# Masked keys on ScalarE, group scores as pair sums on GpSimd, routing weights turned in the attention part

## The chip, the core and the metric

The kernel runs on one core of one Trainium2 chip. The metric is the device time of one launch, in microseconds. TensorE multiplies matrices, VectorE, ScalarE and GpSimd do the elementwise work, and SyncE issues most DMAs. Every engine works through its own queue in program order and waits on semaphores. An instruction that waits therefore holds up everything that is behind it in its queue.

## The reference

Four residual blocks run on x of 4096 tokens by 128 features: (A) a mixture of experts, routed by a context; (B) a mixture of 32 experts with group-limited routing and one shared expert; (C) attention with 16 heads in sequences of 64; (D) an FFN with ternary weights. The part that the change touches is the routing of B:

```
logits = h @ gate_w.T                     # 32 experts, 8 groups of 4
scores = sigmoid(logits)
sc = scores + gate_bias
group_scores = top_k(sc.reshape(-1, 8, 4), 2)[0].sum(-1)   # the two best of each four, added
gidx = top_k(group_scores, 4)[1]          # four groups stay
masked = where(group kept, sc, 0)
tki = top_k(masked, 8)[1]                 # eight experts
tkw = scores[tki] / (scores[tki].sum() + 1e-20) * 2.5
routed = sum_e silu(h @ w_gate[e]) * (h @ w_up[e]) * combine[e] @ w_down[e]
```

and, of C, `scores = Q K^T / sqrt(8)` for each head of eight features.

## The kernel before

Block A runs first, over 39 tiles of 256 rows. Then comes a software pipeline over eight chunks of 512 tokens. In iteration i, chunk B = i is in the experts of block B, chunk C = i - 1 and D = i - 2 are in attention and E = i - 3 is in the end of the FFN. There are eleven iterations. Each has 17 slots e (sixteen pairs of routed experts and the shared expert), and after them an attention part, in which the scores, their exponentials and the weighted sums of chunk C are made together with the last down projections.

In a slot TensorE does `gate_up(B, e)` (three matmuls for the gate into one bank, three for the up into another) and `down(B, e - 3)`. ScalarE does `silu`, VectorE multiplies it by the up result (`pair`, into `b_su`), and GpSimd multiplies that by the routing weights of the two experts (`weigh_pair`, into `b_act`). `gate_up(n)` waits before its up matmuls for `pair(n - 2)`. The weights come through DRAM: `comb_T` transposes `b_comb` on TensorE, `comb_copy` copies it on ScalarE, SyncE stores it (`store_comb`), and `load_spread` loads one row per expert, broadcast over 64 partitions, into a ring of four.

All other work is put into slots by the table `S`, which each engine's loop reads. It holds the slot of every step; steps of different engines stand in different slots on purpose. What comes after the loop over the slots is written out by hand. In the kernel before:

- the routing of the next chunk B + 1: `route` (TensorE) and `score` (ScalarE, the tanh) in slot 12, `route_groups` on VectorE in slot 12, `route_mask` and `route_top` on VectorE in slot 13, `comb_T` on TensorE and `comb_copy` on ScalarE in slot 15. `route_groups` finds the sum of the two best of four with seven minima, maxima and adds;
- `key_mask` on VectorE in slots 11 to 14. It writes the keys (high and low halves, 2 x 512 columns) four times, each time with one head of four left; `scores(C, 0)` in slot 16 waits for all four;
- eight `gather`s for chunk B + 2 on GpSimd, one a slot from slot 8 on, ahead of that slot's `weigh_pair`. For chunk 1 they stand ahead of the loop;
- `weighted(D, 2)` and `weighted(D, 3)` on TensorE in slot 1, `values` in slot 8, `o_T` in slot 4.

```
S = dict(..., weighted=(1, 1), ..., masks=11, ..., v_dve=8, ..., o_T=4, ...,
         route=12, score=12, groups=12, mask=13, top=13, comb_T=15, comb_copy=15, gather=8)
```

Line numbers are those of the profile. `ps_misc` is the bank of `route`, `comb_T`, the values and `weighted(C, 0)`; `cbuf` holds the masked keys; `w` is a name for memory that the attention probabilities and the FFN's activations share; `stage` holds the broadcast weights and the gathered rows.

## Time and profile before

| | us |
|---|---|
| median of three runs | 845.99 |
| lowest, highest | 845.45, 849.64 |
| profiled execution, its own time | 849.74 |
| its span | 847.9 |
| TensorE busy in the span | 664.3 |
| VectorE busy | 528.7 |
| ScalarE busy | 430.6 |
| GpSimd busy | 459.5 |

The mean granted clock of TensorE over the span is 0.918 of full speed. Block A ends at about 211 us; the pipeline over the chunks fills the rest. A middle iteration takes about 71.5 us: the transposes of `b_comb` start at 399.66, 471.11 and 542.63 us. The last chunk leaves the experts at about 754 us, and what follows has attention and FFN alone.

Matmul records overlap, since matmuls are pipelined: in the experts a 512-column matmul starts every 0.215 us, and its record is 0.38 us long. A wait is therefore read from the idle time in brackets behind a row, not from the busy share.

Some durations of the pipeline that the text uses: a `gate_up` is six such matmuls, 1.3 us, and a `down` takes 0.88 us, so that a slot with nothing else lasts 2.17 us. `silu` is 0.6 us and 0.5 where the next instruction follows at once, a product of VectorE 0.69 and 0.6 likewise, `D_lo` the same; a tanh of 128 columns takes 0.28 us. The transposes of `comb_T` take 0.6 us by their records, 0.45 from start to start.

### The profile page before, as it was taken

The numbers are of one execution on the slowest core, as the hardware profiler recorded it, in microseconds if no ns is written. First come the engines' busy times: TensorE is split into PE (matmuls) and PEld (weight loads), VectorE is DVE, ScalarE is ACT, GpSimd is POOL, SyncE is SP. The second block draws the span as 40 slices with busy tenths as digits, with TensorE's granted clock in tenths as the row PEclk, the third lists the DMA queues.
The fourth block names the chain that finished last, engine by engine and source line by source line (L and its number), as shares of the span: only waits on it lengthen the run. The fifth ranks groups of instructions, "written<-read, shape, count | busy, mean of one in ns | idle before, by whom it ended". The sixth has DMA issues, their size and how long they took to land. (4 is left out here: it accounts for less than half of the span.)

```text
span 847.9 us, 18860 instructions
## 1 busy us (share of the span) xinstructions
PE 664.3 (78%) x6780; PEld 492.6 (58%) x6780; DVE 528.7 (62%) x1222; ACT 430.6 (51%) x774; POOL 459.5 (54%) x433
## 2 busy tenths in 40 slices
PE   6046898997069797996999799689789979996853
PEld 6035777776037465674676467467566756765552
DVE  3994876866044648767558667766865765564531
ACT  2654765664124262562664385276257456455533
POOL 3538886660549597177089259619717716614022
PEclk9999999999569998999899899899989999997555
DMA  8521544352124332122123213303312311300000
GB/s 301 183 60 53 156 120 144 82 74 47 42 88 135 84 127 74 51 94 84 55 78 114 63 49 96 100 15 109 85 57 75 102 53 51 126 2 14 2 12 13
DMA packets 52810, 69.33 MB, mean 82 GB/s; under 512 B 9360, under 2 KB 30352, under 8 KB 51824
## 3 DMA queue, kind: packets, MB, share of 16 engines
q1 hardware_dynamic: 48176, 58.81, 21.8%
q0 software_dynamic: 4544, 9.32, 5.4%
q8 instruction: 57, 0.93, 0.5%
q14 instruction: 33, 0.27, 0.1%
HBM read 58.26 MB, written 9.83 MB: 80 GB/s over the span
## 5 line engine op out<-in xcount | busy, mean ns | idle before, releaser
L652 POOL TENSOR_TENSOR b_act<-b_su,stage 128x512 f32<-128x512 f32 x128 | 163.9, 1288 | 179.2 <-DVE b_su L1375 167.7
L1684 PEld LDWEIGHTS ps_out<-wdn,b_act 128*128 128x128 f32 x1088 | 145.0, 197 | 26.9 <-POOL b_act L652 6.9
L1684 PE MATMUL ps_out<-wdn,b_act 128*128 128x128 f32 x1088 | 149.5, 282 | 2.9 <-POOL b_act L652 2.5
L902 ACT ACTIVATE b_silu<-ps 128x512 f32<-128x512 f32 x136 | 80.9, 595 | 133.0 <-PE ps L1524 110.8
L1375 DVE TENSOR_TENSOR b_su<-ps,b_silu 128x512 f32<-128x512 f32 x128 | 88.0, 689 | 89.7 <-ACT b_silu L902 51.0
L679 POOL DMA_INDIRECT a_rows<-x_rows,slot_token x78 | 96.8, 1242 | 43.4 <-issue 19.1
L701 POOL DMA_INDIRECT stage<-y_slots,idx_u x64 | 62.8, 981 | 35.3 <-DMA y_slots<-a_y 23.4
L862 ACT ACTIVATE a_r<-ps,b1T 128x256 f32<-128x256 f32 x156 | 61.3, 476 | 22.4 <-PE ps L1524 17.1
L1522 PE MATMUL ps<-B_hi,wgu_u 128*128 128x512 f16 x136 | 53.9, 396 | 9.1 <-DVE b_su L1375 9.1
L1522 PE MATMUL ps<-w,stage 128*128 x312 | 55.5, 219 | 6.1 <-DVE stage L1243 5.8
L1414 DVE TENSOR_REDUCE c_max<-ps 128x16 f32<-128x1024 f32 x32 | 39.1, 1222 | 28.7 <-PE ps L1738 28.7
L732 POOL TENSOR_TENSOR w<-w 128x512 f16<-128x512 f32 x32 | 36.2, 1155 | 36.8 <-ACT w L947 36.8
L1523 PE MATMUL ps<-w,stage 128*128 x312 | 54.3, 219 | 0.0
L1524 PE MATMUL ps<-w,stage 128*128 x312 | 54.3, 219 | 0.0
L1522 PE MATMUL ps<-B_hi,wgu_g 128*128 128x512 f16 x136 | 53.9, 397 | 0.0
L1523 PE MATMUL ps<-B_lo,wgu_u 128*128 128x512 f16 x136 | 53.8, 396 | 0.0
L1524 PE MATMUL ps<-B_hi,wgu_g 128*128 128x512 f16 x136 | 53.8, 396 | 0.0
L1523 PE MATMUL ps<-B_lo,wgu_g 128*128 128x512 f16 x136 | 53.8, 396 | 0.0
L1524 PE MATMUL ps<-B_hi,wgu_u 128*128 128x512 f16 x136 | 53.5, 393 | 0.0
L1241 DVE CAST stage<-a_r 128x1024 f16<-128x1024 f32 x39 | 27.9, 715 | 40.1 <-ACT a_r L862 39.8
L1745 PE MATMUL ps<-ident,w 128*128 128x128 f32 x256 | 37.8, 294 | 18.4 <-ACT w L924 18.4
L1522 PE MATMUL ps<-a_xT,w 128*128 128x256 f16 x156 | 43.4, 278 | 8.4 <-issue 7.8
(293 smaller groups left out, 1617.9 us busy)
## 6 DMA issues: line engine op xcount, KB each, us to landing
stage<-comb_rows SPq DMA_DIRECT2D x256, 128.0 KB, 2.9
y_slots<-a_y SPq DMA_DIRECT2D x39, 128.0 KB, 2.0
stage<-a_w SPq DMA_DIRECT2D x2, 1024.0 KB, 11.3
x_rows<-a_rows SPq DMA_DIRECT2D x8, 256.0 KB, 2.3
cxC_f<-ctxT SPq DMA_DIRECT2D x8, 256.0 KB, 3.8
out<-a_r SPq DMA_DIRECT2D x8, 256.0 KB, 3.0
a_rows<-x_rows,slot_token POOLq DMA_INDIRECT x78
a_r<-ctxT SPq DMA_DIRECT2D x1, 1024.0 KB, 5.7
```

Of the source, the lines that this page charges most:

```text
L652: pool.tensor_tensor(b_act[:, n % RING, :], b_su[:, q % RING, :], b_sp[:, q % RING, :], ALU.mult)\
L679: pool.indirect_dma_start(a_rows[:, k % 4, h, :], None, x_rows, at)\
L701: pool.indirect_dma_start(a_yg[:, k, j, :], None, y_slots, at).then_inc(a_gathered, 16)
L862: act.activation(a_r[:, k % 2, f, :], h_bank(k, f), ACT.Relu, bias=b1T[:, bass.ds(expert * FC + f, 1)], scale=1.0 / WSCALE)\
L902: act.activation(b_silu[:, n % 2, :], g_bank(n), ACT.Silu, scale=1.0 / WSCALE)\
L1375: TT(b_su[:, q % RING, :], u_bank(n), b_silu[:, n % 2, :], ALU.mult).then_inc(b_u_used, 1)
L1414: chain(dve.tensor_reduce(top, s, AX.X, ALU.max))
L1522: pe.matmul(out, w[0], x[0], start=start, stop=False, skip_group_check=shared)
L1523: pe.matmul(out, w[0], x[1], start=False, stop=False, skip_group_check=shared)
L1524: return pe.matmul(out, w[1], x[0], start=False, stop=stop, skip_group_check=shared)
L1684: last = pe.matmul(ps_out[:, t], b_act[:, n % RING, t], wdn[:, e * P:(e + 1) * P], start=(e == 0 and j == 0), stop=(e == NP - 1), skip_gro ...
L1745: last = pe.transpose(SC[p][:, h // 4, (h % 4) * P:(h % 4 + 1) * P], c_p[:, p % 2, h * P:(h + 1) * P], ident[:, :])
```

## The change

Six things are different.

1. `key_mask` goes from VectorE to ScalarE, in the same slots 11 to 14, as four activations with a scale per partition. It stands there behind that slot's `silu`.
2. `route_groups` goes to GpSimd. The sum of the two best of four is the largest of the six sums of two: two adds build these six, and one `tensor_reduce` on VectorE, in front of `route_mask`, takes the maximum. The sigmoid's scale and offset become a second activation behind the tanh, on ScalarE. For chunk 0 `route_groups` stands behind the eight gathers for chunk 1.
3. `route_top` moves from slot 13 to slot 15.
4. `comb_T` moves out of slot 15 to a place behind `scores(C, 2)` in the attention part, ahead of `probs_T(C, 0)`; `comb_copy` moves behind `exps(C, 1)`. For chunk 0 both stay.
5. The eight gathers are issued behind the last `weigh_pair` of the iteration.
6. Slots: `weighted(D, 3)` 1 to 2, `values` on VectorE 8 to 7, `o_T` 4 to 3, `rstd_D` 7 to 8, `D_hi` 11 to 13.

```diff
+            def route_groups(c):                                  # GpSimd
+                TT = pool.tensor_tensor
+                pool.wait_ge(b_score_ready, c + 1)
+                at_least(pool, b_comb_ready, c)
+                step(TT(b_scb[:, :, :, :].rearrange("p (j g) a b -> p j (g a b)", j=JT), b_sc[:, :, :],
+                        gbias_bc[:, :].unsqueeze(1).to_broadcast([P, JT, E32]), ALU.add))
+                quad = [P, G4, 2, 2]
+                step(TT(b_pairs[:, :, 0:2], b_scb[:, :, :, 0], b_scb[:, :, :, 1], ALU.add))
+                TT(b_pairs[:, :, 2:6].rearrange("p g (a b) -> p g a b", a=2),
+                   b_scb[:, :, 0, :].unsqueeze(3).to_broadcast(quad),
+                   b_scb[:, :, 1, :].unsqueeze(2).to_broadcast(quad), ALU.add).then_inc(b_groups_ready, 1)
...
                 act.activation(b_th[:, :], m("route")[:, 0:JT * E32], ACT.Tanh, scale=0.5 / WSCALE)\
+                   .then_inc(b_tanh_ready, 1)
+                act.wait_ge(b_tanh_ready, c + 1)
+                act.activation(b_sc[:, :, :].rearrange("p j e -> p (j e)"), b_th[:, :], ACT.Copy, bias=0.5, scale=0.5)\
                    .then_inc(b_score_ready, 1)
...
+            def key_mask(c, r):                                   # ScalarE
+                if r == 0:
+                    act.wait_ge(c_k_ready, c + 1)
+                    act.wait_ge(c_kl_ready, c + 1)
+                    at_least(act, c_s_ready, BP * c)
+                act.activation(c_km[:, :, r, :], c_khl[:, :, :], ACT.Copy, scale=headmask[:, r:r + 1])\
+                   .then_inc(c_km_ready, 1)
...
             def route_mask(c):                                    # VectorE
+                dve.wait_ge(b_groups_ready, c + 1)
+                chain(dve.tensor_reduce(b_gs[:, :, :].rearrange("p j g -> p (j g)"), b_pairs[:, :, :], AX.X, ALU.max))
+                chain.sync()
...
-                TS(c_km[:, :, r, :], c_khl[:, :, :], headmask[:, r:r + 1], None, ALU.mult).then_inc(c_km_ready, 1)
```

VectorE, slots 11 to 14 of a middle iteration, before: 1375 is `pair`, 1395 `key_mask`, 1312 to 1328 `route_groups`, from 1334 on `route_mask`.

```order
L1375 TENSOR_TENSOR b_su<-ps,b_silu 128x512
L1395 TENSOR_SCALAR cbuf<-c_khl,headmask 128x2x512
L1312 TENSOR_SCALAR b_sc<-b_th 128x128
L1315 TENSOR_TENSOR b_scb<-b_sc,gbias_bc 128x128
L1319 TENSOR_TENSOR b_mx<-b_scb 128x64
L1320 TENSOR_TENSOR b_mn<-b_scb 128x64
L1322 TENSOR_TENSOR b_t<-b_mx 128x32
L1323 TENSOR_TENSOR b_t<-b_mx 128x32
L1324 TENSOR_TENSOR b_t<-b_mn 128x32
L1326 TENSOR_TENSOR b_t<-b_t 128x32
L1328 TENSOR_TENSOR b_gs<-b_t 128x32
L1375 TENSOR_TENSOR b_su<-ps,b_silu 128x512
```

The same queue in the changed kernel, from the products of slots 11 to 13 (1382 is `pair` now) to `route_top`.

```order
L1382 TENSOR_TENSOR b_su<-ps,b_silu 128x512 x3
L1338 TENSOR_REDUCE b_gs<-b_pairs 128x32
L1341 MAX b_g<-b_gs 128x8 x4
L1343 COPY b_g<-b_g 128x4x4
L1346 MATCH_REPLACE b_gm<-b_g,b_gs 128x8 x4
L1349 SCALAR_TENSOR_TENSOR b_masked<-b_gm,b_scb 128x128
L1382 TENSOR_TENSOR b_su<-ps,b_silu 128x512
L1107 TENSOR_TENSOR D_lo<-ps,D_hi 128x512
L1382 TENSOR_TENSOR b_su<-ps,b_silu 128x512
L1357 MAX b_m<-b_masked 128x8 x4
```

The masks and nine of the small operations are gone from between the products, one reduce has come, and two products now stand between the mask and the top eight.

TensorE, slots 15 and 16 of a middle iteration, before: 1684 is `down`, 1653 `comb_T`, 1738 `scores(C, 0)`.

```order
L1684 MATMUL ps_out<-wdn,b_act 128x128 x4
L1653 MATMUL ps_misc<-ident,b_comb 32x128 x4
L1738 MATMUL ps<-cbuf,c_qh 64x256 x8
L1738 MATMUL ps<-cbuf,c_ql 64x256 x4
L1522 MATMUL ps<-B_hi,wgu_g 128x512
```

TensorE in the attention part of the changed kernel: 1678 is the last `down`, 1732 `scores`, 1647 `comb_T`, 1739 `probs_T`, 1759 `weighted`.

```order
L1678 MATMUL ps_out<-wdn,b_act 128x128 x4
L1732 MATMUL ps<-cbuf,c_qh 64x256 x8
L1732 MATMUL ps<-cbuf,c_ql 64x256 x4
L1647 MATMUL ps_misc<-ident,b_comb 32x128 x4
L1739 MATMUL ps<-ident,w 128x128 x16
L1732 MATMUL ps<-cbuf,c_qh 64x256 x8
L1732 MATMUL ps<-cbuf,c_ql 64x256 x4
L1759 MATMUL ps_misc<-cbuf,w 64x18 x16
```

The four transposes have gone from ahead of the first scores to behind the third.

GpSimd from slot 11 to the next iteration in the changed kernel: 664 is `weigh_pair`, 650 to 654 `route_groups`, 713 `gather`, 639 and 642 the next `rstd`.

```order
L664 TENSOR_TENSOR b_act<-b_su,stage 128x512 x3
L650 TENSOR_TENSOR b_scb<-b_sc,gbias_bc 128x128
L653 TENSOR_TENSOR b_pairs<-b_scb 128x32x2
L654 TENSOR_TENSOR b_pairs<-b_scb 128x32x4
L664 TENSOR_TENSOR b_act<-b_su,stage 128x512 x4
L713 DMA stage<-y_slots,idx_u 128x128 x8
L664 TENSOR_TENSOR b_act<-b_su,stage 128x512
L639 TENSOR_TENSOR C_rstd<-C_var_eps,half_pow 128x4
```

Before, the same stretch alternates one gather and one product.

```order
L701 DMA stage<-y_slots,idx_u 128x128
L652 TENSOR_TENSOR b_act<-b_su,stage 128x512
L701 DMA stage<-y_slots,idx_u 128x128
L652 TENSOR_TENSOR b_act<-b_su,stage 128x512
L701 DMA stage<-y_slots,idx_u 128x128
L652 TENSOR_TENSOR b_act<-b_su,stage 128x512 x2
L640 TENSOR_TENSOR C_rstd<-C_var_eps,half_pow 128x4
```

All eight gathers now stand together behind the last product of the chunk, and the three adds in front of the product of slot 12.

## Rows read from the trace of the kernel before

**Rows 1.** The page: busy time, share of the span and instructions of each engine.

```profile
PE 664.3 (78%) x6780; PEld 492.6 (58%) x6780; DVE 528.7 (62%) x1222; ACT 430.6 (51%) x774; POOL 459.5 (54%) x433
```

**Rows 2.** Waits, whole run: who waited for whom: us in total, times, longest.

```profile
PE ps_misc L1653 <- DVE b_comb L1365: 27.8, 8, 4.2
...
PE ps L1738 <- DVE cbuf L1395: 10.4, 6, 2.0
...
PE ps L1522 <- DVE b_su L1375: 9.1, 6, 1.6
```

**Rows 3.** Timeline of TensorE: start, us, instruction, [idle before <- releaser].

```profile
465.81 0.39 PE L1522 MATMUL ps<-B_hi,wgu_u 128*128 128x512 f16 x1 [1.64 <-DVE b_su L1375]
...
471.11 0.60 PE L1653 MATMUL ps_misc<-ident,b_comb 128*32 128x128 f32 x4 [3.59 <-DVE b_comb L1365]
473.40 0.64 PE L1738 MATMUL ps<-cbuf,c_qh 32*64 32x256 f16 x8 [1.69 <-DVE cbuf L1395]
...
474.19 0.61 PE L1522 MATMUL ps<-B_hi,wgu_g 128*128 128x512 f16 x1
...
479.35 0.39 PE L1798 MATMUL ps_misc<-D_hi,wt 128*128 128x512 f16 x1
...
487.88 1.09 PE L1745 MATMUL ps<-ident,w 128*128 128x128 f32 x8 [1.14 <-ACT w L924]
...
498.90 1.11 PE L1765 MATMUL ps_out<-cbuf,w 128*64 128x18 f32 x32 [0.43 <-ACT w L929]
```

**Rows 4.** Windows: stretch, length, busy PE, PEld, DVE, ACT, POOL, granted clock, DMA, GB/s.

```profile
464.00:482.00 18.00, 11.07 (x70) 6.70 (x69) 12.50 (x42) 4.91 (x7) 7.60 (x7) 0.81 0.30 88
...
676.00:697.00 21.00, 16.57 (x156) 10.96 (x154) 14.56 (x44) 9.00 (x12) 3.96 (x3) 0.92 0.17 54
...
100.00:200.00 100.00, 90.61 (x1147) 77.27 (x1145) 73.42 (x105) 64.12 (x149) 64.53 (x54) 1.00 0.45 103
```

**Rows 5.** Timeline of VectorE, routing of chunk 0, then of a middle chunk.

```profile
238.85 0.19 DVE L1328 TENSOR_TENSOR b_gs<-b_t 128x32 f32<-128x32 f32 x1
...
460.66 1.74 DVE L1319 TENSOR_TENSOR b_mx<-b_scb 128x64 f32<-128x64 f32 x1
...
463.00 1.80 DVE L1326 TENSOR_TENSOR b_t<-b_t 128x32 f32<-128x32 f32 x1
...
465.67 0.47 DVE L1395 TENSOR_SCALAR cbuf<-c_khl,headmask 128x1024 f16<-128x1024 f16 x1
...
466.46 0.84 DVE L1336 COPY b_g<-b_g 128x16 f32<-128x16 f32 x1
...
470.68 0.29 DVE L1365 TENSOR_TENSOR b_comb<-b_ws,b_wrec 128x128 f32<-128x128 f32 x1
```

**Rows 6.** Timelines of VectorE and TensorE, iteration 6, which has no gathers.

```profile
674.84 0.23 DVE L1319 TENSOR_TENSOR b_mx<-b_scb 128x64 f32<-128x64 f32 x1
...
682.16 0.60 PE L1653 MATMUL ps_misc<-ident,b_comb 128*32 128x128 f32 x4 [2.23 <-DVE b_comb L1365]
```

**Rows 7.** Timeline of GpSimd: start of the pipeline, then a middle iteration.

```profile
240.76 0.95 POOL L701 DMA_INDIRECT stage<-y_slots,idx_u  x1 [0.30 <-issue]
250.43 2.48 POOL L652 TENSOR_TENSOR b_act<-b_su,stage 128x512 f32<-128x512 f32 x2 [8.72 <-DMA stage<-comb_rows]
...
497.70 1.28 POOL L652 TENSOR_TENSOR b_act<-b_su,stage 128x512 f32<-128x512 f32 x1 [22.35 <-DVE b_su L1375]
...
500.29 0.20 POOL L643 TENSOR_TENSOR C_offset<-C_neg_mean,C_rstd 128x4 f32<-128x4 f32 x1
```

**Rows 8.** Timeline of ScalarE: `comb_copy` of chunk 0, a 1024-column copy in fp16.

```profile
244.58 0.59 ACT L895 ACTIVATE b_cT<-ps_misc 32x512 f32<-32x512 f32 x1 [5.55 <-PE ps_misc L1653]
...
499.64 1.06 ACT L947 ACTIVATE w<-w 128x1024 f16<-128x1024 f32 x1
```

**Rows 9.** Timelines of GpSimd (`key_lo`) and TensorE (first scores), iteration 8.

```profile
782.65 1.15 POOL L721 TENSOR_TENSOR c_khl<-c_k,c_khl 128x512 f16<-128x512 f32 x1
...
787.57 0.64 PE L1738 MATMUL ps<-cbuf,c_qh 32*64 32x256 f16 x8 [1.96 <-DVE cbuf L1395]
```

More of the change, by code:

```diff
@@ L434, in xchunk @@
             return x_sb[:, bass.ds(c * JT, JT), :]
-        S = dict(scores0=16, probs_T3=0, weighted=(1, 1), heads_norm=(1, 1), norm_C=0, rstd_C=1,
+        S = dict(scores0=16, probs_T3=0, weighted=(1, 2), heads_norm=(1, 1), norm_C=0, rstd_C=1,
                  normalise_C=2, T_C=3, C_hi=3, C_lo=3, q_pe=5, q_act=6, q_lo=7, ctx_hi=0, ctx_lo=1, k_pe=6,
-                 k_act=8, k_lo=9, masks=11, v_pe=8, v_dve=8, gelu_hi=0, gelu_lo=2, d_out=5, d_update=5, o_T=4,
-                 o_hi=5, o_lo=5, project=6, c_update=7, norm_D=7, rstd_D=7, normalise_D=9, T_D=11, D_hi=11,
+                 k_act=8, k_lo=9, masks=11, v_pe=8, v_dve=7, gelu_hi=0, gelu_lo=2, d_out=5, d_update=5, o_T=3,
+                 o_hi=5, o_lo=5, project=6, c_update=7, norm_D=7, rstd_D=8, normalise_D=9, T_D=11, D_hi=13,
                  D_lo=14, weigh=4, combine=5, norm_B=6, rstd_B=6, normalise_B=8, T_B=10, B_hi=10, B_lo=10,
-                 route=12, score=12, groups=12, mask=13, top=13, comb_T=15, comb_copy=15, gather=8)
+                 route=12, score=12, groups=12, mask=13, top=15, gather=17)
         def has(c):
@@ L742, in _ @@
                     gather(1, k, j)
+            route_groups(0)
             for i in range(NC + 3):
@@ L766, in _ @@
                             rstd(nB, B + 1)
+                        if e == S["groups"]:
+                            route_groups(B + 1)
                     if has(B + 2) and S["gather"] <= e < S["gather"] + TOP * JT:
@@ L980, in _ @@
                             key(C)
+                        if S["masks"] <= e < S["masks"] + 4:
+                            key_mask(C, e - S["masks"])
                     if has(D):
@@ L994, in _ @@
                             score(B + 1)
-                        if e == S["comb_copy"]:
-                            comb_copy(B + 1)
                 if has(D):
@@ L1004, in _ @@
                     exps(C, 1)
+                if has(B + 1):
+                    comb_copy(B + 1)
+                if has(C):
                     probs_copy(C, 0)
@@ L1458, in _ @@
             norm_lo(nB, 0)
-            route_groups(0)
             route_mask(0)
@@ L1499, in _ @@
                             norm_lo(nB, B + 1)
-                        if e == S["groups"]:
-                            route_groups(B + 1)
                         if e == S["mask"]:
@@ L1636, in route @@
             def route(c):
-                take(BANK["route"], b_score_ready, c + 1)
+                take(BANK["route"], b_tanh_ready, c + 1)
                 pe.wait_ge(nB.hi_ready, c + 1)
@@ L1857, in _ @@
                             route(B + 1)
-                        if e == S["comb_T"]:
-                            comb_T(B + 1)
                     if has(C) and e == S["scores0"]:
@@ L1881, in _ @@
                     scores(C, 2, 1)
+                if has(B + 1):
+                    comb_T(B + 1)
+                if has(C):
                     probs_T(C, 0)
```

39 lines of the change are left out of this document (5 added, 34 removed).

## The prediction, made before the changed kernel was run

> **What bounds the kernel now.** I read the busy times first. TensorE leads with 664.3 of 847.9 us, the others are at 62% and less [rows 1]. Then the waits of TensorE: in the pipeline it stands still for VectorE at three places [rows 2], and the timeline puts them in a row at the end of every chunk's slots [rows 3]. The up matmuls of slot 15 wait 1.64 us for the product of slot 13; `comb_T` waits 3.59 us for `b_comb`; the first scores wait 1.69 us for the masked keys. After these pauses a 512-column matmul takes 0.61 us where its record is 0.38 otherwise, and this lasts from 473.40 to 479.35. The windows say the same: the granted clock is 0.81 in 464 to 482, that is, TensorE ran in part at 1.2 and not 2.4 GHz, and 1.00 in 100 to 200, where it was never long idle [rows 4]. Outside this place TensorE is nearly gapless, with waits of 1.14 and 0.43 us in attention and behind it [rows 3].
>
> Why VectorE is late there: between the products of slots 12 and 13 it runs a mask and all of `route_groups`. Two tiny operations took 1.74 and 1.80 us, and the same line took 0.23 us in the iteration without gathers [rows 5, 6]. A mask is 0.47 us undisturbed [rows 5]. So some VectorE instructions are held up while GpSimd alternates gathers and products. But gathers aren't all: without them `b_comb` is still waited for, 2.23 us [rows 6].
>
> **Part 1: the three waits.** `comb_T` leaves this place, and VectorE loses four masks and nine small operations. What stays in slots 13 to 15: the reduce of 128x192 (between the 0.29 of a 128-column operation [rows 5] and the 1.06 of a 1024-column copy [rows 8]; I take 0.4), `route_mask` and `route_top`, 4.5 us from the copy's start to the end of `b_comb` [rows 5] and 0.4 for the maxima ahead of it; 0.6 for `D_lo` and for each of three products. That is 7.7 us in three slots of 2.17 us, 6.5 together. TensorE needs product n only at up n + 2, which gives 3 us of slack, so the 1.2 us are covered. New here is VectorE's wait for GpSimd in slot 13, with the products of slots 14 to 16 behind it. The tanh, the second activation (0.28 each) and two semaphore steps of 0.2 give 1.0 us; the three adds on GpSimd come between 0.20 (4 columns) and 1.28 (512 columns) [rows 7], so on that line 0.46, 0.33 and 0.46, with two waits 1.6 in all. Groups are ready 2.6 us after the `route` matmuls, 0.5 us after the product of slot 13 is done. That too fits into the slack, and `weigh_pair(12)` behind the adds has 1.8 us to spare before `down(12)`.
>
> So all three waits go. From the totals [rows 2]: 9.1 us for slot 15; 27.8 less the 4.2 of chunk 0, which is priced below, 23.6; and 10.4 less 2.0 in the last chunk, 8.4. Together 41.1.
>
> **Part 2: the clock.** With no pause the slow stretch behind it should go. 473.40 to 479.35 at half speed loses 3.0 us [rows 3]; by the window it is 0.19 x 18 = 3.4 [rows 4]. Iterations 1 to 5 have such a stretch, 0 and 6 one of half that length (0.08 x 21 = 1.7, by their matmuls 1.6). I take 5 x 3.0 + 2 x 1.6 = 18.2; the bounds are 0, if the clock falls anyway, and 20.4.
>
> **Part 3: comb_T in attention.** Its four transposes take 0.6 us where they are. Behind the third scores they delay `probs_T(C, 0)`, but then TensorE waits 1.14 us for the second exponential anyway [rows 3], so they are free: 3.0 us gained over iterations 2 to 6. `comb_copy`, 0.59 us [rows 8], now stands ahead of the copies of the probabilities, and TensorE's fourth scores wait for the first of these: 0.6 x 6 = 3.6 lost (at least 0, at most 3.6 twice, should its wait for the transposes be open too).
>
> The weights must then reach SBUF in time. In the first chunk 5.3 us lie between the end of the copy (245.17) and the first use [rows 7, 8]. In the attention part the copy would end near 488.4, the weights would land near 493.7, and the first `weigh_pair` starts at 497.70, or 0.6 later. Hidden, with 4.6 us to spare. Iteration 0 has no attention part, and there nothing hides it: after the last `down` come 0.5 us of transposes, 0.7 of copy, 5.3 of transfer and 1.3 of product, 7.8 us, against four `gate_up` of 1.3 us that TensorE can do meanwhile. That is 2.6 lost, and as GpSimd has `rstd` and the context's low half before its next product, about 0.4 more. I take 3.0 (0 to 6, the latter if the clock falls once more).
>
> **Part 4: the gathers.** Eight at 0.95 + 0.30 us [rows 7] are 10 us. In iterations 1 to 5 they lie in the 22.35 us in which GpSimd waits [rows 7]: nothing. In iteration 0 they end together with the transfer of part 3. At the start `route_groups(0)` is behind them: they end at 241.71 [rows 7], the adds at 243.3, the reduce at 243.7, where `b_gs` was ready at 239.04 [rows 5]. `comb_T(0)`, and with it TensorE, waits for that chain: 4.7 lost.
>
> The Trainium skill says against this part, in "GPSIMD Engine Reference", section "Engine selection", that elementwise work with two inputs belongs on VectorE, since GpSimd takes about twice as long. An estimate from that page is 0.6 us an add, where VectorE takes 0.29, and the start would cost 0.4 more. The trace agrees on the direction: 128x512 is 1.28 us on GpSimd.
>
> **Part 5: masks on ScalarE.** A 1024-column copy is 1.06 us there [rows 8]. Per slot ScalarE has silu 0.5, a mask 1.0, and in slots 12 and 13 0.6 to 0.7 more: 2.2 us at most against a period of 2.17. The matmuls that need a silu come two slots later. Cost nothing; if that cover failed, up to 4.2 us for each of seven chunks, 29. In iteration 8 there is no cover: `key_lo` ends at 783.8 and the scores started at 787.57 with four VectorE masks [rows 9]; on ScalarE, behind a normalisation that ends at 784.4, four masks and one copy take 4.6 us. 1.5 lost.
>
> **Part 6: the other slots.** `weighted(D, 3)` one slot later finds its copy ready: 0.43 [rows 3] five times, of which I count 1.5, because the next transposes then wait a little. `values` ahead of the product of slot 8 delays that by 1.4 us, with 0.6 us left before TensorE needs it: nothing.
>
> **The sum.** Gains 41.1 + 18.2 + 3.0 + 1.5 = 63.8; losses 3.6 + 3.0 + 4.7 + 1.5 = 12.8; net 51.0. Against the profiled execution's own time, 849.7, that is 798.7. That execution was 3.75 us above the median of the three runs; the same saving from 845.99 gives 795.0. I say 796.
>
> **The rivals.** (a) ScalarE becomes the bound in slots 11 to 14, where masks, tanh, copy and silu are packed. The silus come late and TensorE waits in each slot. It would give 796 + 29 = 825 at full price, 811 at half. Against it: ScalarE is busy for 51% of the span now [rows 1], and the masks add seven times 4.2 us, less than 4%. 11%. (b) VectorE is still late, since copies and reduces are held up by GpSimd's products as 0.84 us for a 16-column copy shows [rows 5], and its wait for the groups adds to that. Then one of the three waits, 1.6 to 2.2 us, returns with its slow stretch of 3.0 in seven chunks: 33, so 829. 6%. (c) The weights come late in every chunk, because eight gathers share the DMA queues with them: 5 us more than their 4.6 spare is needed before it costs much; then 6 x 5 = 30, 826. 4%. (d) Slower than before: TensorE, which then never pauses, is no longer granted its full clock. Half speed for 102 us more than now takes the whole 51 us back, and from there on it is slower; for 120 us it gives 855. Against it: the granted clock was 1.00 in the 100 us with TensorE at 90.61 busy, and the low clock stands only behind pauses [rows 4]. 2%. (e) The pauses go, but others of the same length open elsewhere, so that nothing measurable comes of it: 846. 2%.
>
> **How the numbers follow.** The forecast has 75%, its own range 786 to 808: the bounds of the parts are 785.6 (clock 20.4, `comb_copy` free, start of chunk 1 free, plus some 2 us of waits in attention) and, for the clock half regained, 805, with 3 us for what I overlooked. To it come half of (a): the range is 785 to 814. A difference below 0.5%, about 4 us, can't be told from none here. Faster: 75 + 11 + 6 + 4 = 96, less 1 for a sum of mishaps: 95. Same 3, slower 2.
>
> **What would show it.** No wait of `comb_T`, no wait of scores for `cbuf` but in iteration 8, and a clock near 1.00 between slots 14 and 16 prove parts 1 and 2. A wait of some 9 us ahead of `comb_T(0)` proves part 4, a wait of `down(1, 0)` for `b_act` part 3. Waits of TensorE for `b_silu` would speak for (a), for `b_su` for (b), of GpSimd for the broadcast rows in the middle iterations for (c). The forecast is wrong if iterations stay longer than 63 us; it needs 71.5 less 10.3.

## The result, and the profile after

| us | before | after |
|---|---|---|
| median (4 runs each, taken together) | 847.82 | 797.18 |
| lowest, highest | 845.45, 851.15 | 791.32, 799.93 |
| profiled execution's span | 847.9 | 798.1 |
| mean granted clock | 0.918 | 0.933 |

The ratio is 0.9391 (95% interval 0.932 to 0.9462), that is 51 us less. The forecast was 796, with a saving of 51.0. The spans differ by 49.8 us.

The page, busy times of the changed kernel (columns as in [rows 1]):

```profile
PE 648.3 (81%) x6780; PEld 487.5 (61%) x6780; DVE 475.6 (60%) x1126; ACT 464.2 (58%) x814; POOL 460.5 (58%) x457
```

VectorE has lost 53 us and ScalarE has gained 34; neither of them is near TensorE.

Waits of the changed kernel (columns as in [rows 2]):

```profile
PE ps_misc L1647 <- DVE b_comb L1372: 8.5, 1, 8.5
...
PE ps_out L1678 <- POOL b_act L664: 5.5, 2, 2.8
...
PE ps L1732 <- ACT cbuf L946: 3.6, 1, 3.6
...
PE ps L1516 <- DVE b_su L1382: 2.0, 4, 0.5
```

The 27.8, 10.4 and 9.1 us of [rows 2] have become 8.5, 3.6 and 2.0. What is left stands outside slots 13 to 16: `comb_T` waits once, for chunk 0; the scores wait once, in iteration 8; and the up matmuls wait four times 0.5 us, in slot 10. TensorE's timeline has them in order (columns as in [rows 3]):

```profile
247.97 1.01 PE L1647 MATMUL ps_misc<-ident,b_comb 128*32 128x128 f32 x4 [8.49 <-DVE b_comb L1372]
...
256.83 1.16 PE L1678 MATMUL ps_out<-wdn,b_act 128*128 128x128 f32 x8 [2.76 <-POOL b_act L664]
...
299.98 1.13 PE L1678 MATMUL ps_out<-wdn,b_act 128*128 128x128 f32 x8 [2.78 <-POOL b_act L664]
302.86 1.12 PE L1525 MATMUL ps<-ident,C_xn 128*128 128x128 f32 x4 [1.75 <-ACT C_xn L841]
...
438.49 0.39 PE L1516 MATMUL ps<-B_hi,wgu_u 128*128 128x512 f16 x1 [0.48 <-DVE b_su L1382]
...
464.05 1.09 PE L1739 MATMUL ps<-ident,w 128*128 128x128 f32 x8 [0.75 <-ACT w L951]
...
742.12 0.64 PE L1732 MATMUL ps<-cbuf,c_qh 32*64 32x256 f16 x8 [3.62 <-ACT cbuf L946]
```

Between 438.49 and 464.05 no row shows a wait: the slots 11 to 16, where 6.9 us were lost in [rows 3], run through.

The matmuls that wait there, `probs_T(C, 1)` behind the exponentials of `w`, make a good mark for an iteration, since they come once in each at the same point. Before they stand at 346.90, 416.35, 487.88, 559.46, 631.10, 697.64 and 757.29 us, after at 344.28, 402.95, 464.05, 525.17, 588.48, 650.63 and 710.24. The iterations between them took 69.5, 71.5, 71.6, 71.6, 66.5 and 59.7 us, and now take 58.7, 61.1, 61.1, 63.3, 62.2 and 59.6. So 44.4 us of the saving lie there, 2.6 ahead of the first mark and 2.7 behind the last.

Windows between the first mark and the sixth, and behind the seventh, first of the kernel before, then of the changed one (columns as in [rows 4]):

```profile
347.00:697.00 350.00, 306.80 (x3148) 216.99 (x3148) 238.56 (x588) 191.56 (x323) 201.44 (x183) 0.96 0.24 75
```

```profile
757.29:847.90 90.61, 56.00 (x642) 42.27 (x642) 36.01 (x79) 39.67 (x53) 20.50 (x21) 0.64 0.03 10
```

```profile
344.00:650.00 306.00, 296.71 (x3148) 214.51 (x3148) 203.41 (x529) 212.23 (x349) 205.57 (x200) 0.98 0.29 86
```

```profile
710.24:798.10 87.86, 51.52 (x642) 39.67 (x642) 34.27 (x75) 43.73 (x57) 20.49 (x21) 0.70 0.03 10
```

With the same 3148 matmuls, TensorE's idle time fell from 350 - 306.8 = 43.2 us to 306 - 296.7 = 9.3, and its busy time from 306.8 to 296.7. The first, 33.9 us, is waits; the second, 10.1 us, is mostly clock (and a little overlap of records). In the tail the work is the same, and the 2.7 us are the clock too, 0.70 against 0.64, although TensorE waits 1.66 us longer there for the masks (3.62 against the 1.96 of [rows 9]): it was busy 4.5 us less.

The clock between, in two windows of the changed kernel (slots 11 to 16 of a middle iteration, then the attention part of a later one):

```profile
443.00:461.00 18.00, 18.00 (x179) 12.66 (x178) 11.71 (x41) 12.92 (x18) 13.22 (x15) 1.00 0.21 63
...
525.00:540.00 15.00, 14.54 (x174) 10.21 (x176) 7.95 (x21) 10.47 (x14) 2.27 (x2) 0.77 0.26 81
```

The first answers to the 0.81 of [rows 4]: the clock is 1.00 and TensorE never idle. The second was not foreseen. TensorE was busy for 14.54 of 15 us and still fell to 1.2 GHz for a part of them.

VectorE, start of the pipeline and then slots 11 to 15 of a middle iteration (columns as in [rows 5]):

```profile
243.20 0.35 DVE L1338 TENSOR_REDUCE b_gs<-b_pairs 128x32 f32<-128x192 f32 x1 [7.01 <-POOL b_pairs L654]
...
447.91 0.35 DVE L1338 TENSOR_REDUCE b_gs<-b_pairs 128x32 f32<-128x192 f32 x1
...
448.70 0.43 DVE L1343 COPY b_g<-b_g 128x16 f32<-128x16 f32 x1
...
449.84 0.65 DVE L1349 SCALAR_TENSOR_TENSOR b_masked<-b_gm,b_scb 128x128 f32<-128x128 f32 x1
```

GpSimd, the same two places (columns as in [rows 7]):

```profile
240.88 0.95 POOL L713 DMA_INDIRECT stage<-y_slots,idx_u  x1 [0.30 <-issue]
241.84 0.47 POOL L650 TENSOR_TENSOR b_scb<-b_sc,gbias_bc 128x128 f32<-128x128 f32 x1
...
446.57 0.46 POOL L650 TENSOR_TENSOR b_scb<-b_sc,gbias_bc 128x128 f32<-128x128 f32 x1 [1.98 <-ACT b_sc L907]
447.10 0.30 POOL L653 TENSOR_TENSOR b_pairs<-b_scb 128x64 f32<-128x64 f32 x1
447.48 0.40 POOL L654 TENSOR_TENSOR b_pairs<-b_scb 128x128 f32<-128x128 f32 x1
```

ScalarE, a mask in a middle iteration (columns as in [rows 8]):

```profile
444.44 1.14 ACT L946 ACTIVATE cbuf<-c_khl,headmask 128x1024 f16<-128x1024 f16 x1
```

In the middle iteration `b_pairs` is ready at 447.88, when VectorE has just ended a product: the reduce at 447.91 waits for nothing. At the start the same chain is bare. The adds stand behind the last gather, the reduce waits 7.01 us, and `comb_T` waits 8.49 where it waited 4.16 before. The first `down` then waits 2.76 us and not 1.92, and 3.4 us at half speed follow it, from about 258.1, which the kernel before has not: its matmuls start every 0.43 us there and not every 0.215.

### The profile page after: what moved, and what is told of

It reads as the page before. It is cut to its first block and busy times, and to the rows that moved or that the text cites. A ratio compares the mean times of both kernels' runs of the same rounds, so it can differ in the third digit from the quotient of the medians.

```text
span 798.1 us, 18835 instructions
## 1 busy us (share of the span) xinstructions
PE 648.3 (81%) x6780; PEld 487.5 (61%) x6780; DVE 475.6 (60%) x1126; ACT 464.2 (58%) x814; POOL 460.5 (58%) x457
## 5 line engine op out<-in xcount | busy, mean ns | idle before, releaser
L664 POOL TENSOR_TENSOR b_act<-b_su,stage 128x512 f32<-128x512 f32 x128 | 161.2, 1274 | 111.0 <-DVE b_su L1382 98.0
L1678 PEld LDWEIGHTS ps_out<-wdn,b_act 128*128 128x128 f32 x1088 | 141.8, 192 | 26.5 <-issue 6.5
L1678 PE MATMUL ps_out<-wdn,b_act 128*128 128x128 f32 x1088 | 145.3, 277 | 5.5 <-POOL b_act L664 5.5
L691 POOL DMA_INDIRECT a_rows<-x_rows,slot_token x78 | 93.5, 1198 | 47.0 <-issue 17.5
L713 POOL DMA_INDIRECT stage<-y_slots,idx_u x64 | 61.1, 955 | 41.6 <-DMA y_slots<-a_y 23.4
L1516 PE MATMUL ps<-B_hi,wgu_u 128*128 128x512 f16 x136 | 52.9, 389 | 2.0 <-DVE b_su L1382 2.0
L1516 PE MATMUL ps<-B_hi,wgu_g 128*128 128x512 f16 x136 | 53.0, 390 | 0.0
L1518 PE MATMUL ps<-B_hi,wgu_g 128*128 128x512 f16 x136 | 53.0, 390 | 0.0
L1518 PE MATMUL ps<-B_hi,wgu_u 128*128 128x512 f16 x136 | 52.2, 384 | 0.0
```

The lines of the kernel that those rows point to most:

```text
L664: pool.tensor_tensor(b_act[:, n % RING, :], b_su[:, q % RING, :], b_sp[:, q % RING, :], ALU.mult)\
L691: pool.indirect_dma_start(a_rows[:, k % 4, h, :], None, x_rows, at)\
L713: pool.indirect_dma_start(a_yg[:, k, j, :], None, y_slots, at).then_inc(a_gathered, 16)
L1516: pe.matmul(out, w[0], x[0], start=start, stop=False, skip_group_check=shared)
L1518: return pe.matmul(out, w[1], x[0], start=False, stop=stop, skip_group_check=shared)
L1678: last = pe.matmul(ps_out[:, t], b_act[:, n % RING, t], wdn[:, e * P:(e + 1) * P], start=(e == 0 and j == 0), stop=(e == NP - 1), skip_gro ...
```

## The experiments

The theory is the prediction's: three separate pieces of lateness, each with its own wait, and a clock that follows the waits. The rivals are that one part does nearly all of it, so that the others are only carried along; that a part helps only where another has been made; and that GpSimd's adds are themselves worth something. So each of four parts was made alone in the kernel before, and each was undone alone in the changed one; of the slot moves of item 6 only that of `values` was tried by itself. Each kernel ran on one chip beside runs of the kernel before, and its ratio is against those. Masks, gathers and `comb_T` made alone and `comb_T` undone shared one chip; the other three undone and the first version that takes back losses shared a second; the rest ran on a third. Of these the changed kernel ran on the third only, so against it on the other two the ratios are compared. With their intervals, a difference of some 4 to 6 us can't be told from none.

### Each part alone in the kernel before

**The masks on ScalarE alone.**

```diff
-            def key_mask(c, r):    # VectorE, slots 11 to 14
-                ...
-                TS(c_km[:, :, r, :], c_khl[:, :, :], headmask[:, r:r + 1], None, ALU.mult)...
+            def key_mask(c, r):    # ScalarE, slots 11 to 14
+                ...
+                act.activation(c_km[:, :, r, :], c_khl[:, :, :], ACT.Copy, scale=headmask[:, r:r + 1])...
```

> The kernel before with one part alone: the four masks of the keys on ScalarE. My theory (VectorE is late because of the sum of masks, group scores and held-up small operations, so one part alone takes away only its own share): of the three waits that of the scores for the masks goes (1.69 us), the group scores start 0.9 us earlier, b_comb is still waited for by about 3 us, and half of the slow stretch stays: about 825 us. Rival (the masks are the whole delay, 5.8 us of VectorE a chunk, and the other parts only follow from it): all three waits and the slow stretch go, about 800 us. Rival (ScalarE becomes the bound with the masks): TensorE waits for b_silu in slots 12 to 15, no gain, 840 us or more.

Measured: 838.01 us, ratio 0.9864 (0.9817 to 0.9911), 11.6 us less where some 21 were expected. The wait of slot 15 is 1.64 us as before. TensorE's timeline behind it (columns as in [rows 3]):

```profile
467.95 0.60 PE L1654 MATMUL ps_misc<-ident,b_comb 128*32 128x128 f32 x4 [3.52 <-DVE b_comb L1376]
469.26 0.64 PE L1739 MATMUL ps<-cbuf,c_qh 32*64 32x256 f16 x8 [0.71 <-DVE D_lo L1088]
```

The scores no longer wait for masks, but for `D_lo`, which is next in VectorE's queue. The wait of `comb_T` hardly moved, 3.52 against 3.59. So the masks weren't what made `b_comb` late. A middle chunk still has 5.9 us of waits, and over iterations 0 to 6 the half-speed time only fell from 40.8 to 34.0 us, where it was to be halved.

**The gathers behind the products alone.**

```diff
-         ..., comb_T=15, comb_copy=15, gather=8)
+         ..., comb_T=15, comb_copy=15, gather=17)
```

> The kernel before with one part alone: the eight gathers behind the last pair of a chunk. Theory (the gathers hold up VectorE's small operations, 3.0 us a chunk): the chunks look like the one that has no gathers now, with waits of about 2.2 us for b_comb and 1.7 us for the masks and none in slot 15, 15 us less in five chunks, some 7 us more by shorter slow stretches, 3.4 us back at the end of iteration 0, where the gathers stand ahead of the first product: about 827 us. Rival (GpSimd's products hold up VectorE just as much, the gathers are nothing): 846 to 849 us.

Measured: 834.05 us, ratio 0.9827 (0.9781 to 0.9872).

```profile
463.91 0.60 PE L1653 MATMUL ps_misc<-ident,b_comb 128*32 128x128 f32 x4 [2.22 <-DVE b_comb L1365]
```

The scores still wait 1.69 us for the masks. The wait of slot 15 is gone and that of `comb_T` is down to what iteration 6 had without gathers [rows 6]. The 7 us that shorter slow stretches were to give did not come: over iterations 0 to 6 it is 40.8 us at half speed as before. At the end of iteration 0, `down` now waits 3.79 us behind the eight gathers, with the transposes still in slot 15.

**`comb_T` and `comb_copy` in the attention part alone**, with the top eight in slot 15.

```diff
-         ..., mask=13, top=13, comb_T=15, comb_copy=15, gather=8)
+         ..., mask=13, top=15, gather=8)
...
                     scores(C, 2, 1)
+                if has(B + 1):
+                    comb_T(B + 1)
```

> The kernel before with one part alone: the transposes of the routing weights and their copy in the attention part, the top eight in slot 15. Theory (VectorE stays late, so the scores now wait for the masks where comb_T waited for b_comb): the wait in slot 15 stays, the scores wait about 3.1 us for the masks, in all 2.8 us a chunk gained, 3.6 us lost to comb_copy ahead of the copies of the probabilities and 2.5 us at the end of iteration 0: about 832 us. Rival (the transposes are what TensorE waits for, 3.6 us and the clock): 846 less 41, about 805 us.

Measured: 832.43 us, ratio 0.9792 (0.9742 to 0.9842).

```profile
467.50 0.64 PE L1739 MATMUL ps<-cbuf,c_qh 32*64 32x256 f16 x8 [3.34 <-DVE cbuf L1396]
```

The wait of slot 15 stays at 1.64. The 3.59 and 1.69 us behind it have become 3.34. Part of what `comb_T` had waited for is now waited for by the scores, since VectorE itself was that far behind.

**The group scores on GpSimd alone.**

```diff
-                            route_groups(B + 1)    # VectorE: nine small operations
+                            route_groups(B + 1)    # GpSimd: three adds
...
+                chain(dve.tensor_reduce(b_gs..., b_pairs[:, :, :], AX.X, ALU.max))
```

> The kernel before with one part alone: the group scores on GpSimd. Theory (GpSimd needs 2.4 us a slot there against 2.17, its adds come 2 us late, VectorE waits for them, and gathers go on holding up its copy and its products of masks): no gain, and 4.5 us lost at the start: 845 to 860 us. Rival (taking nine operations off VectorE, 5 us a chunk, is what counts): 820 us or less.

Measured: 851.08 us, ratio 1.0028 (1.0003 to 1.0054). The waits:

```profile
PE ps_misc L1645 <- DVE b_comb L1360: 35.6, 8, 8.5
...
PE ps_out L1676 <- POOL b_act L664: 7.2, 6, 1.4
```

VectorE has nine operations less, and `comb_T` waits longer, 35.6 us for 27.8; 4.3 of the difference is chunk 0. In a middle chunk it waits 4.19 for 3.59 us, the scores 1.29 for 1.69, and the 1.64 of slot 15 have turned into 1.41 of a `down` for GpSimd. That is 6.9 us as before, with VectorE now waiting for adds that are late in GpSimd's queue. The slow stretch behind it is even longer, 10.2 us for 6.8.

The four alone make 11.6, 15.6, 17.2 and -1.9 us against their own runs of the kernel before, 42.5 together, where the whole change makes 51. The parts made alone therefore leave some 8 us that only come together, or from the slot moves.

### Each part undone in the changed kernel

**`comb_T` and `comb_copy` back in slot 15, the top eight in slot 13.**

```diff
-         ..., mask=13, top=15, gather=17)
+         ..., mask=13, top=13, comb_T=15, comb_copy=15, gather=17)
```

> The changed kernel with one part undone: comb_T and comb_copy in slot 15 and the top eight in slot 13, as before. Theory (with masks, group scores and gathers gone VectorE is in time, so the place of the transposes is worth little): a pause of about 0.8 us and 0.45 us of transposes a chunk, 7.5 us, against 3.6 us of comb_copy and 3 us at the end of iteration 0 given back: 795 to 801 us. Rival (its place in attention is what removes the wait of 3.6 us and the slow stretch): 820 us or more.

Measured: 811.65 us, ratio 0.9554 (0.9487 to 0.962), 14 us more than the whole.

```profile
458.72 0.60 PE L1646 MATMUL ps_misc<-ident,b_comb 128*32 128x128 f32 x4 [0.90 <-DVE b_comb L1371]
460.03 0.41 PE L1731 MATMUL ps<-cbuf,c_qh 32*64 32x256 f16 x8 [0.71 <-DVE D_lo L1106]
```

It lies between both expectations. A middle iteration without a slow stretch takes 63.0 us, where the changed kernel has 61.1: 1.6 us of waits and the transposes are back, and attention's waits make up for a little. Six such chunks are 12 us. Between the first mark and the last there are three slow stretches of 3.4 us, in sum the 10.2 us that the changed kernel's profile has there, so the clock has no part in it. The expectation also had 3 us given back at the end of iteration 0, and they were not:

```profile
299.94 1.48 PE L1677 MATMUL ps_out<-wdn,b_act 128*128 128x128 f32 x8 [3.77 <-POOL b_act L664]
```

With the 1.39 us of the transposes of `C_xn` behind it this is 5.2 us, where the changed kernel waits 2.78 and 1.75, and 6.8 us at half speed follow and not 3.4. The place of `comb_T` is thus not all that costs them. The eight gathers, from 288.72 to 298.50, stand ahead of that product in GpSimd's queue, and it starts at 298.52.

**The masks back on VectorE.** The edit is the first one, the other way round.

> The changed kernel with one part undone: the masks on VectorE again, in the same slots. Theory (VectorE's slack of about 1.8 us in slots 12 to 16 is not enough for four masks of 0.5 us undisturbed and up to 2 us beside a product of GpSimd): TensorE waits 1 to 2 us a chunk for products or masks, partly with a slow stretch, and the last chunk gets 1.6 us back: about 805 us. Rival (the slack covers them): 795 us, by the last chunk. Rival (masks are the whole delay): 835 us or more.

Measured: 804.55 us, ratio 0.9495 (0.9449 to 0.954), 7 us more by the medians and 9 by the ratios, as expected. The scores wait again, and for the masks:

```profile
455.68 0.41 PE L1731 MATMUL ps<-cbuf,c_qh 32*64 32x256 f16 x8 [1.69 <-DVE cbuf L1391]
```

All its waits for `cbuf` come to 10.7 us, the 1.96 of iteration 8 among them, where the changed kernel has 3.6. The difference is 7.1 us. Neither rival holds.

**The gathers back in slots 8 to 15.**

```diff
-         ..., mask=13, top=15, gather=17)
+         ..., mask=13, top=15, gather=8)
```

> The changed kernel with one part undone: the gathers in slots 8 to 15 again. Theory (few operations are left on VectorE that a gather can hold up, and they are covered): GpSimd needs 2.4 us a slot against 2.17, so the group scores come up to 2 us later; 797 to 803 us, with 2 to 3 us given back at the end of iteration 0. Rival (gathers beside VectorE's work are the cause by themselves): 3.0 us and a slow stretch of 3.0 in five chunks, 827 us.

Measured: 834.32 us, ratio 0.9809 (0.9753 to 0.9865), 37 us more by the medians and 35 by the ratios. My theory fell here. I had thought that with masks, adds and `comb_T` gone from VectorE's way a few held-up operations would find slack. TensorE's waits in slots 13 to 16 of a middle iteration:

```profile
602.20 1.16 PE L1678 MATMUL ps_out<-wdn,b_act 128*128 128x128 f32 x8 [0.96 <-POOL b_act L664]
606.32 0.64 PE L1732 MATMUL ps<-cbuf,c_qh 32*64 32x256 f16 x8 [2.96 <-DVE D_lo L1107]
```

GpSimd in the same stretch:

```profile
597.19 1.28 POOL L664 TENSOR_TENSOR b_act<-b_su,stage 128x512 f32<-128x512 f32 x1
598.42 0.46 POOL L650 TENSOR_TENSOR b_scb<-b_sc,gbias_bc 128x128 f32<-128x128 f32 x1
...
599.87 0.98 POOL L713 DMA_INDIRECT stage<-y_slots,idx_u  x1
600.88 1.27 POOL L664 TENSOR_TENSOR b_act<-b_su,stage 128x512 f32<-128x512 f32 x1
```

And VectorE:

```profile
599.76 0.35 DVE L1338 TENSOR_REDUCE b_gs<-b_pairs 128x32 f32<-128x192 f32 x1 [2.11 <-POOL b_pairs L654]
...
600.56 1.63 DVE L1343 COPY b_g<-b_g 128x16 f32<-128x16 f32 x1
...
602.89 1.84 DVE L1349 SCALAR_TENSOR_TENSOR b_masked<-b_gm,b_scb 128x128 f32<-128x128 f32 x1
```

Two things come together. The adds start at 598.42, behind a gather and a product, and VectorE waits 2.11 us for them with the product of slot 14 behind it. Then a copy and a select, 0.43 and 0.65 us in the changed kernel, take 1.63 and 1.84: 2.4 us more. The copy starts during the gather's issue (599.87 to 600.85) and ends at 602.19, when GpSimd's product ends at 602.15.

**Gathers and group scores undone**, to part these two. With the groups on VectorE there is no wait for GpSimd, but VectorE has nine more operations to be held up.

```diff
-         ..., mask=13, top=15, gather=17)
+         ..., mask=13, top=15, gather=8)
...
-                            route_groups(B + 1)    # GpSimd
+                            route_groups(B + 1)    # VectorE, as in the kernel before
```

> The changed kernel with two parts undone: the gathers in slots 8 to 15 and the group scores on VectorE. It tells apart why the gathers cost 37 us there. Theory A (the adds of the group scores stand in GpSimd's queue behind gathers and products and come 2.1 us late, and all of routing with them): with the group scores on VectorE the lateness goes, 810 to 818 us. Theory B (gathers hold up VectorE's small operations by 1.5 us a time, wherever they run): the group scores on VectorE are held up too, as they were in the kernel before, and it stays at 828 us or more.

Measured: 818.85 us, ratio 0.9649 (0.9603 to 0.9696), just above what theory A gave and far from theory B. Against the 0.9809 above this is 0.016, some 14 us, in favour of VectorE. With the group scores on VectorE in both, the gathers cost 0.9649 less 0.9388 (the next run), some 22 us. Those are mostly TensorE's waits: its middle iterations take 65.0 us without a slow stretch, against 61.1. The 14 us are another matter. TensorE's pauses in slots 13 to 16 of a middle chunk are nearly the same in both kernels, 3.9 us with the adds on GpSimd and 3.6 here, but in iterations 1 to 6 the half-speed time is 30.6 us there and 6.8 here, which is worth 11.9 us. That the lateness of the adds brings the low clock is not shown. VectorE:

```profile
584.79 2.02 DVE L1332 TENSOR_TENSOR b_mx<-b_scb 128x64 f32<-128x64 f32 x1
...
587.41 1.81 DVE L1339 TENSOR_TENSOR b_t<-b_t 128x32 f32<-128x32 f32 x1
```

GpSimd:

```profile
584.44 0.98 POOL L702 DMA_INDIRECT stage<-y_slots,idx_u  x1 [0.16 <-DMA stage<-comb_rows]
585.43 1.29 POOL L653 TENSOR_TENSOR b_act<-b_su,stage 128x512 f32<-128x512 f32 x1
...
586.88 0.98 POOL L702 DMA_INDIRECT stage<-y_slots,idx_u  x1 [0.16 <-issue]
587.88 1.27 POOL L653 TENSOR_TENSOR b_act<-b_su,stage 128x512 f32<-128x512 f32 x1
```

Both operations of some 0.2 us start within an issue and end with the product that follows it: 586.81 and 586.72, 589.22 and 589.15.

**The group scores alone back on VectorE**, the gathers staying behind the products.

> The changed kernel with one part undone: the group scores on VectorE again, as nine small operations. Theory: 2.4 us of VectorE in slot 12 against 0.4, no wait for GpSimd; the slack covers it or nearly so (0 to 1 us a chunk), and the start of the pipeline gets 4.3 us back, because chunk 0 no longer waits behind eight gathers: 793 to 800 us. Rival (the group scores are the main part of the gain): their 5 us a chunk come back with the slow stretch, 830 us or more.

Measured: 797.74 us, ratio 0.9388 (0.9343 to 0.9434), where the changed kernel has 0.9391 (0.932 to 0.9462). The move to GpSimd is worth nothing in total, to within some 4 us. In its trace the first scores of five chunks wait 0.65 us for `D_lo`, 3.3 together, which those of the changed kernel do not, while `comb_T` of chunk 0 waits 4.16 us and not 8.49, 4.3 less. The one about pays for the other.

### A version that takes back the losses

> The changed kernel with its three losses mended: the group scores of chunk 0 ahead of the gathers for chunk 1, the transposes of iteration 0 in slot 16, the masks of the last chunk on VectorE. Theory (the losses are where the traces show them): 4.3 us of the wait of 8.5 us ahead of comb_T(0), 2 to 3 us of the wait of 2.8 us of down(1, 0), 1.6 us of the last chunk: about 788 us against 797. Rival (other waits take their place): no difference from the changed kernel.

```diff
             rstd(nB, 0)
+            route_groups(0)
             for j in ...:
                 gather(1, k, j)
-            route_groups(0)
...
+                        if i == 0 and e == 16:
+                            comb_T(B + 1)          # and comb_copy on ScalarE
...
+                        if not has(B) and S["masks"] <= e < S["masks"] + 4:
+                            key_mask(C, e - S["masks"])    # on VectorE, iteration 8
```

Measured: 792.03 us, ratio 0.934 (0.9283 to 0.9398), against 0.9391 for the changed kernel. That is 4 us by the ratios, where 9 were expected, and the intervals overlap. Its waits are shorter, though:

```profile
PE ps_misc L1659 <- DVE b_comb L1374: 5.0, 2, 4.4
PE ps_out L1690 <- POOL b_act L664: 3.6, 2, 2.1
PE ps L1528 <- DVE b_su L1384: 2.0, 4, 0.5
PE ps L1744 <- DVE cbuf L1404: 2.0, 1, 2.0
```

The 8.5 are back to 4.4, the 3.6 to 2.0 and the 5.5 to 3.6. At the end of iteration 0, 1.59 us of `down` and 1.74 of the transposes of `C_xn` are left: the eight gathers end at 292.03, and the product that `down` needs starts at 292.05. The 2.0 us of slot 10 remain. The next kernel takes those too; the changed kernel ran again beside it:

```diff
-         ..., v_dve=7, ...
+         ..., v_dve=8, ...
```

> The changed kernel with the group scores of chunk 0 ahead of the gathers, the transposes of iteration 0 in slot 16, the masks of the last chunk on VectorE (as b_all), and the values on VectorE in slot 8 again. Theory (the wait of 0.5 us of the up matmuls of slot 10 comes from the values ahead of the product of slot 8): 2 to 2.5 us less than b_all by these waits, so 7 to 8 us less than the changed kernel. Rival (the wait only moves to another slot, since the values bank is given free later): no difference from b_all, 5 us less than the changed kernel.

> The changed kernel as it is, beside the next three kernels on one chip: 0.939 of the kernel before.

Measured on one chip: 789.92 us (787.03 to 794.15), ratio 0.9297 (0.926 to 0.9335), and 797.56 (793.67 to 800.62), ratio 0.9395 (0.9353 to 0.9437), for the changed kernel. The version is 7.6 us faster than the change, as expected, and their intervals are apart. The waits for `b_su` are gone from its trace. It has the lowest median of all.

## Why the prediction was right, step by step

**The sum.** 51.0 were forecast and 51 measured, on 796 and 797.18. The main part, the three waits, came as priced. That the rest fits too is partly luck. From the two profiles, gains are 41.1 for the waits, 11.9 for the clock up to iteration 6, 4.5 for the clock in the tail, 2.4 for shorter waits of `probs_T` and 2.1 for `weighted`. Losses are 5.1 at the start, 3.9 at the end of iteration 0, 2.0 in slot 10, 1.7 for the masks of iteration 8 and 1.7 for the fourth scores. That makes 47.6 of the 49.8 us between the spans. The clock gave 6 us less than forecast there, and the tail 4.5 that were not forecast.

**Part 1, the three waits (41.1).** Right. None of them stands in slots 13 to 16, groups are there when VectorE is (447.88 and 447.91), and a middle iteration takes 61.1 us, where the forecast had 71.5 less 10.3. Its sign of being wrong was iterations longer than 63 us. One is, with 63.3, and it is the one with 6.8 us at half speed. The idle time between the marks can be put together from rows: four iterations with 6.9 and one with 3.9 us of waits [rows 3, 6], 31.6; in attention 0.4 less five times and 0.43 four times, 3.7; against them the new 0.5 in slot 10 four times and 0.29 five times, 3.5. That makes 32 where 33.9 were measured.

**Part 2, the clock (18.2).** The mechanism was right, the size wasn't. No slow stretch follows slots 14 to 16, since there is no pause in front of one. But the clock fell at 529 us for 6.8 us and at 594 us for 3.4, where TensorE had not paused for more than 0.75 us; these iterations took 63.3 and 62.2 us and not 61.1. Between the marks the half-speed time went from 30.6 to 10.2 us, and half of the difference, 10.2, is the 10.1 us that TensorE was busy less. Iteration 0 keeps its stretch behind the new waits at its end, and has a new one of 3.4 us at its start. Over iterations 0 to 6 it is 40.8 us before and 17.0 after, and half of the difference is 11.9, where 18.2 were forecast. The forecast had also priced a full stretch at 3.0 us, where 6.8 us at half speed are 3.4.

**Part 3, `comb_T`.** The transposes are free: `probs_T` is waited for 0.75 us and no longer 1.15. The copy costs half of what was forecast: the fourth scores wait 0.29 us, 1.7 in all, where the forecast had 0.6 a chunk and 3.6. The weights never kept GpSimd waiting in a middle iteration. For the end of iteration 0, 3.0 us were forecast. There `down` waits 2.78 and the transposes of `C_xn` 1.75, where these waited 0.62 before: 3.9. With the slow stretch of 3.4 us behind them it is 5.6, close to the upper bound of 6, which had been given for just this case. The chain was only half of the story: the last gather ends at 298.05 and the product starts at 298.58, so without the transfer the gathers alone would hold it almost as long, as the kernel with `comb_T` back in slot 15 shows. The prediction had them end together and priced them once, which was right for the sum.

**Part 4, the gathers and the start.** 4.7 lost at the start were forecast; 8.49 less 4.16 is 4.3. What the forecast did not have is the 0.8 us more that the first `down` waits and the 3.4 us at half speed behind it, 1.7 us; the second `down` comes 6.1 us later than before and the third 6.7. An add of 128 columns took 0.46, of 64 columns 0.30, and the broadcast one 0.40, where the sum had 0.46, 0.33 and 0.46. The estimate made from the Trainium skill's "GPSIMD Engine Reference", section "Engine selection", was 0.6 an add. The measurement decides against that size. It bears out the page's direction, since VectorE's 0.29 is still the shorter. What the prediction did not see is how much this part carries: "nothing" in the middle was right as its cost, but its gain was hidden in the other parts' waits. Without it the same kernel is 35 to 37 us slower.

**Part 5, masks on ScalarE.** Free in the middle, as said; a mask takes 1.14 us there, and no wait of TensorE for `b_silu` has come. Rival (a) fell with that. In iteration 8 the loss was forecast as 1.5 and is 1.66.

**Part 6, the other slots.** This step failed: `values` ahead of the product of slot 8 was to cost nothing, with 0.6 us left. TensorE waits 0.48 to 0.50 us in four iterations, 2.0 in all. The 1.4 us of `values` was right (1.38), and so was the slack in the kernel before: the product of slot 8 ends at 449.34 there and its up matmul starts at 451.28, 1.94 us, less 1.38. What failed is that the other operations ahead of it would keep their length. VectorE, then GpSimd, in the changed kernel:

```profile
435.41 0.92 DVE L1100 TENSOR_SCALAR D_neg_mean<-D_mean_var 128x4 f32<-128x4 f32 x1
```

```profile
435.05 1.26 POOL L664 TENSOR_TENSOR b_act<-b_su,stage 128x512 f32<-128x512 f32 x1
```

An operation of four columns takes 0.92 us where it took 0.17 before, and ends at 436.33, when GpSimd's product ends at 436.31. The update of `x_sb` ahead of it takes 1.53 us and not 1.19. Together that is 1.1 us more, which turns 0.6 us of slack into a wait of 0.5. It is so in each of the four iterations that wait, 3 to 6; in iterations 2 and 7 the first takes 0.17 us, and nothing waits there. With `values` behind the product the waits are gone, although the 0.92 us stay. The 0.43 us of `weighted` is gone as forecast.

**The rivals.** None of them is in the trace at its price. The waits for `b_su`, named as the sign of (b), are there, and they do come from held-up operations, but as 2.0 us in slot 10 and not as 33. (d), a clock that falls without pauses, exists, but as 10.2 us in two stretches, not as 102 us.

**The range.** 785 to 814 held it. The changed kernel's own four runs span 8.6 us (791.32 to 799.93) and their mean clocks 0.943 to 0.933 in the same order, so about 1% of the time goes with where the clock happens to fall.

## What to carry to other kernels

When several waits stand in one row behind one late engine, price them together, and look for what delays that engine: here undoing the move of the gathers, which took no instruction off VectorE, cost the most. Work that is offloaded to an engine's queue is only as early as the instruction ahead of it there, so clear that queue first, and check the first and the last pass through the loop by themselves, since what is hidden in the middle is bare there. Slack is read for operations as long as they are now; when another engine's work moves beside them they can get longer, and a slack of 0.6 us is no cover for that.

## What the runs showed of the hardware that was not expected

**Small VectorE operations end with GpSimd's product.** In these traces a VectorE operation on SBUF of 0.2 to 0.5 us often took 1.1 to 2.3 us and ended within 0.3 us behind the end of a GpSimd product: 1.74, 1.80 and a mask of 2.30 us in the kernel before, 1.63 and 1.84 us with the gathers undone, 2.02 and 1.81 with both undone. Those of 1.6 us and more started ahead of the product, while GpSimd still issued a gather. Maxima, and products that read PSUM, kept their length beside them. The Trainium skill says in "SBUF — State Buffer", section "Who interferes with whom", that VectorE and GpSimd share a pair of ports under an exclusive lock. That they end with the product agrees with it.

The hold reaches back into the issue, but the issue alone doesn't hold. Take the VectorE operations of at most 128 columns on SBUF, other than maxima, replacements and reduces, that start during the issue of a gather after 200 us in twelve of the kernels. Where a product follows the issue within 0.1 us, all 69 that start up to 0.32 us into the issue keep their 0.18 to 0.32 us. All 82 that start from 0.35 us on take 1.38 to 2.03 us and end 0.03 to 0.16 us behind the product. Where another gather, a wait or a pause follows the issue, none of 158 that start equally late takes more than 0.39 us: in the changed kernel, `b_comb` at 454.71, 0.76 us into an issue with another gather behind it, takes its 0.29. By these counts the hold belongs to the product that comes directly behind, and starts some 0.65 us ahead of its row. Why that early isn't shown. Held operations need no gather, either: the 0.43 and 0.65 us of the copy and the select in the changed kernel, and the 0.92 us of part 6, end with GpSimd's product or less than 0.2 us behind it.

**The clock falls without a pause too.** TensorE's pauses in slots 13 to 16 and the half-speed time behind them go together only in part (iterations 2 to 5):

| kernel | pauses in a middle chunk, us | at half speed behind them |
|---|---|---|
| before | 6.9 | 6.8 us, each chunk |
| only the groups moved | 6.9 | 10.2 us, each |
| only the masks moved | 5.9 | 6.8 or 3.4 us, each |
| only `comb_T` moved | 5.0 | 6.8 us once, 3.4 us twice, once none |
| only the gathers moved | 3.9 | 6.8 us three times, 3.4 us once |
| gathers undone | 3.9 | 6.8 us, each |
| gathers and groups undone | 3.6 | 3.4 us, twice |
| masks undone | 1.7 | 3.4 us, twice |
| `comb_T` undone | 1.6 | 3.4 us, three times |
| groups undone | 0.65 | 6.8 us once, 3.4 us once |
| changed kernel, first profile | none | 6.8 us once, 3.4 us once |
| changed kernel, run again | none | never |
| losses taken back | none | never |
| losses taken back, `values` in slot 8 | none | 6.8 us once, 3.4 us once in iteration 6 |

With 5.9 and 6.9 us of pauses it came every time, with 5.0 it failed to come once. With 3.9 it came always, with 3.6 twice, and with none the same kernel had it in one profile and not in the next. So it can't be computed from the pauses alone. What sets off the stretches that no pause precedes is open; no experiment here isolates it. The two profiles of the changed kernel have spans of 798.1 and 794.3 us.
